# Causal attention on eight cores: the four PSUM banks of a head group made as one block, masks first, scores in alternate row halves

## The diff under test

It is in `late_order()`, in the functions that issue TensorE's products, and in which of the `pT` slots an exponential fills.

A phase of four banks (CMAX or CEXP of one group) becomes one block on TensorE. The block first waits until all four of its ring banks are free. It then issues four mask products, one per bank, each with a mask broadcast to two copies of 128 columns, so that one product of 256 columns takes the place of two of 128. Only then does it wait for the operands of the scores (`q_in`, `k_in`, or `shifted`), and issues eight score products that add to the masks: for each pair of banks i = 0, 1 and inside it o = 0, 1, so that neighbouring products use the two row halves in turn and write different banks. The banks of the narrow scores come first in both phases; for CEXP this swaps the order of before. Each bank is announced by its own last product.

Because a phase cannot be cut any more, `late_order()` puts all four items together where they had been spread between other items. Reductions and exponentials stay one instruction per bank. Their order on VectorE and ScalarE follows the list.

```diff
--- before.py
+++ after.py
@@ -631,6 +631,7 @@
 QSTEPS = Quantizer.STEPS
 NOT_ON_ACT = ("UP", "DOWN", "ROUT", "CMAX", "COUT", "XAPPLY", "XQUANT", "HQUANT", "KSTACK", "KREST", "QSTACKB")
+PAIRED = ("CMAX", "CEXP")
 WITHOUT_PE = ("XNORM", "XAPPLY", "XQUANT", "SIGMOID", "HQUANT", "KREST")
@@ -1208,20 +1209,22 @@
     tops = lambda q: [("CMAX", (0, q, j)) for j in range(4)]
-    exps = lambda q: [("CSHIFT", (0, q))] + [("CEXP", (0, q, j)) for j in range(4)]
+    exps = lambda q: [[("CSHIFT", (0, q))], [("CEXP", (0, q, j)) for j in range(4)]]
+    one = lambda items: [[x] for x in items]
+    flat = lambda lists: [x for items in lists for x in items]
     tokens, hidden, gates, down = token_items(1), hidden_items(1), gate_items(1), down_items(1)
     causal = causal_items(1)
     out = tokens[0:1] + [("CVAL", 1)] + tops(0) + tokens[1:3]
-    out += woven(tokens[3:], exps(0)) + tops(1)[0:2]
-    out += gates[0:5] + tops(1)[2:] + tops(2)[0:1] + gates[5:] + tops(2)[1:] + [("CVALUE", (0, 0))]
-    out += woven(hidden[0:8], exps(1) + exps(2)) + hidden[8:]
+    out += flat(woven(one(tokens[3:]), exps(0)))
+    out += gates[0:5] + tops(1) + gates[5:] + tops(2) + [("CVALUE", (0, 0))]
+    out += flat(woven(one(hidden[0:8]), exps(1) + exps(2))) + hidden[8:]
     centre, variance, r_in, r_out = recurrence_items(1)
-    out += down[0:3] + tops(3)[0:2] + down[3:] + [centre] + tops(3)[2:] + [variance, ("CVALUE", (0, 1)), ("CDEN", (0, 0))]
-    out += exps(3)[0:1] + [r_in] + exps(3)[1:3] + [r_out] + exps(3)[3:]
+    out += down[0:3] + down[3:] + [centre] + tops(3) + [variance, ("CVALUE", (0, 1)), ("CDEN", (0, 0))]
+    out += exps(3)[0] + [r_in] + exps(3)[1] + [r_out]
     centre, variance, natural, *stacks = query_items(1)
     out += [centre, ("CVALUE", (0, 2)), variance, ("CDEN", (0, 1)), natural, ("CVALUE", (0, 3)), ("CDEN", (0, 2))]
     out += stacks + [("CDEN", (0, 3))]
-    out += causal[0:8] + [("COUT", 0)] + causal[8:17] + norm_items(0, FINISH)[0:1] + causal[17:24] + norm_items(0, FINISH)[1:] + causal[24:]
+    out += causal[0:8] + [("COUT", 0)] + causal[8:17] + norm_items(0, FINISH)[0:1] + causal[17:26] + norm_items(0, FINISH)[1:] + causal[26:]
     return out + norm_items(1, FINISH) + [(kind, n) for kind in ("FINAL", "TOKENS") for n in range(B)]
@@ -1384,17 +1387,28 @@
                              src[:, k, h:h + 2, :].rearrange("p h r -> p (h r)"), identb)
             return ins
-        def masked(mask, diagonal, q, o, lhs, lhs_cols, rhs, rhs_cols):
+        def start_with_mask(o, mask, w, diagonal):
+            part = out[o][:, 0:2 * w].rearrange("p (i c) -> p i c", i=2)[:, :, diagonal:diagonal + P]
+            mm(part, identb, self.masks[:, mask, :].unsqueeze(1).broadcast_to([P, 2, P]), start=True, stop=False,
+               skip_group_check=True)
+        def scores(q, out, lhs, lhs_cols, rhs, rhs_cols):
             w = rhs_cols.stop - rhs_cols.start
-            rows = slice(64 * o, 64 * o + 64)
+            last = [None, None]
             for i in range(2):
-                mm(out[:, w * i:w * i + w], lhs[rows, 2 * q + i, lhs_cols], rhs[rows, 2 * q + i, rhs_cols],
-                   start=True, stop=False, skip_group_check=True)
-                c = w * i + diagonal
-                ins = mm(out[:, c:c + P], identb, self.masks[:, mask, :], start=False, stop=True, skip_group_check=True)
-            return ins
+                for o in range(2):
+                    rows = slice(64 * o, 64 * o + 64)
+                    last[o] = mm(out[o][:, w * i:w * i + w], lhs[rows, 2 * q + i, lhs_cols], rhs[rows, 2 * q + i, rhs_cols],
+                                 start=False, stop=True, skip_group_check=True)
+            return last
+        def both_made(last):
+            for x in last:
+                x.then_inc(self.made, 1)
         if kind == "WEIGHT":
             pe.wait_ge(self.weights.quantised, 2 if key < 2 else 4)
@@ -1457,24 +1471,27 @@
             ins = turn(self.Qn[n], 4 * int(kind == "QSTACKB"), 4)
         elif kind == "CMAX":
             q, j = rest
+            pe.wait_ge(self.masks_in, 2)
+            for o in range(4):
+                start_with_mask(o, BY_QUERY, *((P, 0) if o < 2 else (L, P)))
             pe.wait_ge(*((self.q_in_a, at["QSTACKA", n]) if q < 2 else (self.q_in_b, at["QSTACKB", n])))
             pe.wait_ge(self.k_in, at["KSTACK", (n, q // 2)])
-            if j < 2:
-                ins = masked(BY_QUERY, 0, q, j, self.Qu[n], slice(0, P), self.Ks[n], slice(0, P))
-            else:
-                ins = masked(BY_QUERY, P, q, j - 2, self.Qu[n], slice(P, L), self.Ks[n], slice(0, L))
+            both_made(scores(q, out[0:2], self.Qu[n], slice(0, P), self.Ks[n], slice(0, P)))
+            both_made(scores(q, out[2:4], self.Qu[n], slice(P, L), self.Ks[n], slice(0, L)))
+            return
         elif kind == "CSHIFT":
             pe.wait_ge(self.shift_split, 4 * self.group[n, rest[0]] + 4)
             ins = turn(self.Qn[n], 2 * rest[0], 2)
         elif kind == "CEXP":
             q, j = rest
+            for o in range(4):
+                start_with_mask(o, BY_KEY, P if o < 2 else L, 0)
             pe.wait_ge(self.shifted, at["CSHIFT", (n, q)])
-            if j < 2:
-                ins = masked(BY_KEY, 0, q, j, self.Ks[n], slice(0, P), self.Qs[n], slice(0, L))
-            else:
-                ins = masked(BY_KEY, 0, q, j - 2, self.Ks[n], slice(P, L), self.Qs[n], slice(P, L))
+            both_made(scores(q, out[0:2], self.Ks[n], slice(P, L), self.Qs[n], slice(P, L)))
+            both_made(scores(q, out[2:4], self.Ks[n], slice(0, P), self.Qs[n], slice(0, L)))
+            return
         elif kind == "CVALUE":
             q, i = rest[0], at["CVALUE", key] - 1
             pe.wait_ge(self.exped, at["CEXP", (n, q, 3)])
@@ -1571,7 +1588,7 @@
             i = at["CVALUE", (n, q)] - 1
             if j == 0 and i >= 2:
                 act.wait_ge(self.made, self.place[self.values[i - 2]])
-            dst, w = (self.pT[i % 2][:, j, :], KCH) if j < 2 else (self.pT[i % 2][:, 2, L * (j - 2):L * (j - 1)], L)
+            dst, w = (self.pT[i % 2][:, j - 2, :], KCH) if j >= 2 else (self.pT[i % 2][:, 2, L * j:L * j + L], L)
             activation(dst, src[:, 0:w], ACT.Exp).then_inc(self.exped, 1)
         elif kind == "CVALUE":
             copy(self.accS[n][:, rest[0], :], src[:, 0:L]).then_inc(self.acc_out[n], 1)
@@ -1760,18 +1777,21 @@
                                          start=True, stop=True)
                 for kind, key in order:
-                    if kind in WITHOUT_PE:
+                    if kind in WITHOUT_PE or (kind in PAIRED and key[2] > 0):
                         continue
                     if (kind, key) == late.values[0]:
                         pe.wait_ge(acc_zeroed, 2)
                     keep_warm(WAITS.get((kind, key), 0))
+                    keys = [key] if kind not in PAIRED else [key[0:2] + (j,) for j in range(4)]
                     if kind != "CVALUE":
-                        i = where[kind, key] - len(ring)
-                        if i >= 0:
-                            last = users[i]
-                            pe.wait_ge(late.freed[last[0]], late.at[last])
-                    late.pe(pe, kind, key, bank(kind, key) if kind != "CVALUE" else None)
+                        for k in keys:
+                            i = where[kind, k] - len(ring)
+                            if i >= 0:
+                                last = users[i]
+                                pe.wait_ge(late.freed[last[0]], late.at[last])
+                    out = None if kind == "CVALUE" else [bank(kind, k) for k in keys]
+                    late.pe(pe, kind, key, out if kind in PAIRED or kind == "CVALUE" else out[0])
             @block.scalar
             def _(act):
```

## The computation

```python
x = x + _L1_xattn_ref(ctx_1024, ctx_1024, _layernorm(x), Wk, Wv, Wq, Wo)

def _L1_xattn_ref(k, v, q, Wk, Wv, Wq, Wo):
    ...
    qp = qp / jnp.sqrt(jnp.asarray(D, qp.dtype))
    scores = jnp.einsum('bhqd,bhkd->bhqk', qp, kp)
    causal = jnp.tril(jnp.ones((Sq, Sk), dtype=bool))
    scores = jnp.where(causal[None, None, :, :], scores, -jnp.inf)
    attn = jax.nn.softmax(scores, axis=-1)
    out = jnp.einsum('bhqk,bhkd->bhqd', attn, vp)
    ...
    return out @ Wo.T
```

## The kernel as it stood

| | before |
|---|---|
| median of 3 runs | 409.94 us (406.40 to 410.12) |
| the profiled execution's own time | 411.86 us |
| its span, core 1, the slowest | 410.3 us |
| spans of the eight cores | 402.4 to 410.3 us |
| median of the cores of die 0, of die 1 | 407.0 us, 407.7 us |
| PE, DVE, ACT, POOL busy | 364.6, 239.2, 219.4, 79.4 us |
| TensorE clock granted, mean of core 1 | 0.875 |

### Profiler output for the unedited kernel

The page is one execution under the profiler, slowest core; times in us unless marked ns, Lnnn a source line. Parts: engine busy times, 40 slices in busy tenths (PEclk is TensorE's granted clock), DMA queues, the critical chain, the costliest instruction groups (busy, mean ns, idle before and its releaser), DMA issues. The chain is left out here.

```text
span 410.3 us, 9587 instructions; the slowest of 8 cores (402.4 to 410.3 us)
## 1 busy us (share of the span) xinstructions
PE 364.6 (89%) x3082; PEld 172.8 (42%) x3082; DVE 239.2 (58%) x581; ACT 219.4 (53%) x358; POOL 79.4 (19%) x150
## 2 busy tenths in 40 slices
PE   7579796699999899999988998998998998999794
PEld 2247664335433333334433333435354545543342
DVE  0656553667798788898699799324539122422021
ACT  1183243453277678787667786894243246033344
POOL 4074045164000020000306025001001011200000
PEclk9689898899999999999999999999568569665568
DMA  6994222101222100000000000000000000000000
GB/s 179 322 306 129 90 107 104 79 2 37 84 106 107 74 2 2 2 2 2 0 2 4 2 2 2 2 2 2 1 0 2 1 2 0 2 2 2 0 2 26
DMA packets 6672, 18.37 MB, mean 45 GB/s; under 512 B 912, under 2 KB 2912, under 8 KB 6624
## 3 DMA queue, kind: packets, MB, share of 16 engines
q1 hardware_dynamic: 6128, 17.59, 12.5%
q10 hardware_dynamic: 496, 0.16, 0.2%
HBM read 15.84 MB, written 1.90 MB: 43 GB/s over the span
## 5 line engine op out<-in xcount | busy, mean ns | idle before, releaser
L1101 DVE TENSOR_REDUCE mpart<-ring 128x1 f32<-128x401 f32 x256 | 134.6, 570 | 24.9 <-PE ring L894 23.1
L1059 ACT ACTIVATE pT<-sT 128x1024 f32<-128x1024 f32 (+1 forms) x104 | 104.7, 1023 | 19.4 <-PE sT L910 17.7
L894 PE MATMUL ring<-Kst,Qu 64*128 64x401 f16 x256 | 76.0, 336 | 4.7 <-DVE mpart L1101 3.2
L925 PE MATMUL acc<-pT,v 128*9 128x256 f32 (+1 forms) x832 | 64.2, 381 | 0.0
L894 PEld LDWEIGHTS ring<-Kst,Qu 64*128 64x128 bf16 x256 | 22.6, 93 | 61.0 <-issue 55.6
L910 PE MATMUL sT<-Qs,Kst 64*128 64x256 bf16 (+1 forms) x416 | 45.9, 272 | 0.1
L1396 PE MATMUL lring<-l_masks,identb 128*128 128x128 bf16 x128 | 34.0, 266 | 0.0
L1678 DVE TENSOR_REDUCE c_nmax<-lring 128x2 f32<-128x256 f32 (+1 forms) x32 | 17.5, 556 | 27.2 <-PE lring L1396 27.0
L1393 PE MATMUL lring<-Qs,Kst 64*128 64x256 bf16 (+1 forms) x64 | 20.2, 315 | 6.2 <-ACT Qs L1567 6.2
L1575 ACT ACTIVATE Kst<-lring 128x512 f32<-128x512 f32 (+1 forms) x32 | 15.7, 490 | 18.5 <-PE lring L1396 18.4
L910 PEld LDWEIGHTS sT<-Qs,Kst 64*128 64x128 f16 (+1 forms) x416 | 17.2, 95 | 12.6 <-issue 8.9
(11 more groups left out here) (342 smaller groups left out, 514.4 us busy)
## 6 DMA issues: line engine op xcount, KB each, us to landing
Kst<-kscr SPq DMA_DIRECT2D x32, 200.1 KB
xnat<-in_x_rows_dram SPq DMA_DIRECT2D x4, 512.0 KB, 12.3
xcols<-in_x_cols_dram SPq DMA_DIRECT2D x4, 512.0 KB, 13.3
ctxT<-in_ctx_cols_dram SPq DMA_DIRECT2D x2, 800.5 KB, 11.0
kscr<-khl SPq DMA_DIRECT2D x4, 400.2 KB
wt<-in_weights_dram SPq DMA_DIRECT2D x1, 576.0 KB, 15.2
cm<-in_const_mats_dram SPq DMA_DIRECT2D x1, 512.0 KB, 13.5
wp<-in_wp_dram SPq DMA_DIRECT2D x2, 256.0 KB, 10.5
```

Of the source, the lines that this page charges most:

```text
L894: mm(bank("UNIT", n)[:, 0:UCOL], Qu[b][64 * o:64 * o + 64, 2 * q + i, P * half:P * half + P], keys.Kst[b][64 * o:64 * o + 64, 2 * q + i, 4 ...
L925: ins = mm(acc[32 * i:32 * i + HD + 1, 0:L], keys.v9[b][0:r, kt, 4 * q + i, :], pT[s % PBUF][0:r, i % 2, L * (i // 2):L * (i // 2) + L], s ...
L1059: activation(pT[s % PBUF][0:r, :, :], sT[s % 2][0:r, :, :], ACT.Exp).then_inc(exp_done, 1)
L1101: v.tensor_reduce(mpart[gr % 2][:, half, 2 * i + o, c:c + 1], bank("UNIT", n)[:, 0:UCOL], AX.X, ALU.max)\
```

## Measured

The kernel now needs 8.0% less time.

| | before | after |
|---|---|---|
| median | 410.03 us (406.4 to 427.2, 4 runs) | 376.45 us (375.33 to 377.14, 4 runs) |
| the profiled execution's own time | 411.86 us | 376.41 us |
| span of the slowest core | 410.3 us, core 1 | 374.8 us, core 5 |
| spans of the eight cores | 402.4 to 410.3 us | 370.1 to 374.8 us |
| last stage, median of the eight cores | 122.9 us | 90.8 us |

The ratio is 0.9205 with an interval of 0.9141 to 0.927. Ratios are formed from undisturbed runs alone, medians from all, so a ratio is not always the quotient of the medians beside it.

The account below looks back on a forecast made before the run. TensorE's own row of work was taken to bound the last stage. Gains of 9.8 us in batch 1's chain and 15.0 in its attention sum to 24.8, giving 385 us against the 409.94 median, range 380 to 391.

Parts of the forecast that it names:

- rival B: Clock granted more: most of the 33.6 us at half clock would run at full; 7 us less, 378 us; chance 0.12.
- What a block costs: TensorE's masks and scores per block: 1.7 us at half clock, 0.95 at full, against 4.0 and 2.8.
- steps (1) to (5): Batch 1's chain, 285 to 348 us, from the first maxima to its attention: gain reaching 9.8 us at 348.55.
- step (1): Tokens: quantiser and exponentials' products end earlier, so the tokens' transposes start at 293.85, 5.6 us earlier.
- step (3): Hidden layer: quantiser ends at 312.8, its transposes start at 312.9, 7.9 us earlier than before.
- Its other sign: Last stage: the forecast fails if the first CEXP block's scores don't start 1 us earlier.
- step (5): Behind the centring product: maxima block 1.7 us against 2.2, recurrence's next step regains some 0.4; 9.8 us gained at 348.55.
- Waits for banks in batch 1's attention: From 348.55 us: four blocks wait for banks, 5.2 us together, in an attention that gains 15.0 us.
- Rival D: Readers take over fully, reading of four banks exposed between blocks: 400 to 406 us, chance 0.07; beyond 414, 0.04.
- the clock term of the sum: Batch 1's attention: durations at the clock of before, such as COUT 3.5 us, values and denominators 2.43 us.
- Rival A: Clock granted less: about 8 us of full-clock products on the path take twice as long, 393 us; chance 0.18.
- rival C: Score halves do not overlap: a block 1.4 us longer, on the path in 10 of 16, 399 us; chance 0.05.

Follow-up runs that it names:

- e7: Changed kernel with each block in two halves, each bank waited for by itself, second pair's masks behind first pair's scores: 372.31 us, stage 85.3 us.
- e6: Changed kernel plus 16 warm products (computing nothing used) ahead of blocks that wait for banks: 378.15 us, stage 88.8 us.
- e5: Changed kernel without the last stage's 28 warm products, which compute nothing that is used: 380.5 us, stage 94.2 us.
- e12: Changed kernel, but each bank's 256-column mask stands right ahead of its own two scores: 394.91 us, stage 103.7 us.
- e2: Changed kernel, but a pair of banks' scores go through one row half first, then the other: 380.42 us, stage 90.8 us.
- e11: Changed kernel, but one row half's scores for all four banks are issued before the other half's: 382.22 us, stage 91.7 us.
- e4: Changed kernel, but a block's masks are issued only after the wait for the scores' operands: 382.58 us, stage 96.9 us.
- e9: Half blocks of e7 plus 20 more warm products in waits its trace showed: 372.82 us, stage 82.2 us.

## Review

### Why the prediction was right or wrong, point by point

The direction and the mechanism held. The size did not: the forecast was 385 us with a range of its own from 380 to 391, and 376.45 us lies beside rival B (378), at the low end of the whole range. By the ratio (0.9205 of 409.94) it is 377.4, just inside it. Pieces of the chain, core 1 of before against core 5 of after, between the starts of the steps named:

| up to | predicted gain | measured |
|---|---|---|
| transposes of the tokens, after's L1429 | 5.6 | 5.6 |
| transposes of the hidden layer, L1438 | 2.3 | 3.6 |
| centring product, L1446 | 1.1 | 2.8 |
| the next, first block of batch 1's attention | 0.8 | 2.2 |
| output product of batch 1 (predicted to the last CVALUE) | 15.0 | 20.3 |
| the end | 0 | 0.1 |
| sum | 24.8 | 34.4 |

By the medians of the eight cores the sum is 32.1, since core 1 of before spent some 2.4 us more than others in the first piece. On the other seven cores that piece is 3.1 to 3.8 us longer than in after. So the 5.6 us, right to the tenth, hold for the core that was read and not for the kernel, and the agreement is partly luck: the rows came from an unusual core. To the last CVALUE alone the attention gained 46.5 - 26.9 = 19.6 us.

**What a block costs: right.** 0.97 and 1.70 us were measured for 0.95 and 1.7.

**Batch 1's chain, steps (1) to (5): the waits right, the gain too small.** Timeline of core 5 of after, the landmarks.

```profile
292.89 0.47 PE L1429 MATMUL lring<-cm,l_ytok 128*128 128x128 f32 x2 [1.26 <-DVE l_ytok L573]
297.73 1.12 DVE L1644 TENSOR_TENSOR q_t<-lring,q_t 128x352 f32<-128x352 f32 x2 [4.99 <-PE lring L1433]
304.04 0.93 DVE L556 TENSOR_REDUCE q_top<-l_h 128x22 f32<-128x352 f32 x2
310.59 0.86 PE L1438 MATMUL lring<-cm,l_h 128*128 128x128 f32 x6 [0.48 <-DVE l_h L573]
312.20 1.54 PE L1442 MATMUL lring<-l_hqT,l_wd 128*128 128x256 f32 x6 [0.74 <-ACT l_hqT L1561]
314.41 0.67 PE L1446 MATMUL lring<-xT,cm 128*128 128x256 f32 x2 [0.68 <-DVE xT L1651]
```

L1429 now waits for the quantiser alone, as step (1) said, and the hidden transposes for theirs, as step (3) said. The quantiser starts 304.04 - 297.73 = 6.3 us after the products that begin at L1644, where I had 306.4 - (305.07 - 5.6) = 6.9 and before it was 5.5: two more reductions and the wait for the first bank cost 0.8 us instead of 1.4. From L1438 to L1446 the trace shows 3.82 us, and core 1 of after shows what the same instructions take at half clock:

```profile
307.94 1.51 PE L1438 MATMUL lring<-cm,l_h 128*128 128x128 f32 x6 [0.71 <-DVE l_h L573]
310.06 2.90 PE L1442 MATMUL lring<-l_hqT,l_wd 128*128 128x256 f32 x6 [0.61 <-ACT l_hqT L1561]
313.63 0.77 PE L1446 MATMUL lring<-xT,cm 128*128 128x256 f32 x1 [0.68 <-DVE xT L1651]
```

5.69 us. Against the 6.59 of before that is a gain of 0.9, near the 1.1 predicted; the other 1.9 us are the clock.

Two waits in this stretch were not foreseen. The prediction called itself failed if waits appeared in front of the masks in the stretch of the quantisers, and they did: on core 5 the masks at 301.07, 304.26 and 306.95 us waited 1.53, 0.67 and 0.71 us for banks, 2.9 in all. They cost nothing there, since the hidden transposes behind them still waited last for the quantiser (0.48 us at L1438). Its other sign stayed away: counted from the stage's start, the first exponentials' scores start 1.8 us earlier (7.07 for 8.87). Behind the centring product the transposes of the last group waited 1.59 us for GpSimd's split of the maxima, with the recurrence's first product behind them in TensorE's order. That wait lies on the chain that ended last, and step (5) has no term for it.

**Waits for banks in batch 1's attention: right.** 5.6 us for a predicted 5.2. Rival D, that the readers take over fully, needed 15. The Trainium skill, "TensorEngine Tiling (Array Packing)", section "PSUM Bottleneck", warns of this; the trace agrees in kind, and e7 shows its price, 5.5 us of a stage of 90.8.

**The step that failed is the clock term of the sum.** The durations of DOWN, COUT, values, denominators and of the blocks from group 1 on were taken at before's clock, half for most of 362 to 396 us. I had the other case as rival B, at 0.12 of the chance. COUT (L1513) starts at 336.91 and takes 1.99 us instead of 3.73; all of 310.2 to 344.3 us is at full clock. Rival A, less clock than forecast, did not come: the stage's clock rose from 0.708 to 0.88 while TensorE's idle time rose. Its reasoning holds in part, as e6 shows. That the clock is worth microseconds by itself is shown by core 1 above (1.9 us), by e5 (3.4 us lost) and by e6 (2.0 us gained), each with the chain's own products unchanged.

For the attention an estimate can be made from the rows. Block 2, COUT, block 3 and the first exponentials' block were predicted at 1.3, 3.5, 1.7 and 1.7 us. At full clock they took 0.97, 2.15 (339.06 - 336.91), 0.97 and 0.97, which is 3.1 less. Values and denominators were predicted at 2.43 and took 1.32 (356.09 - 354.77), 1.1 less. Together this is 4.2 of the 4.6 us by which 19.6 exceeds 15.0. How the whole excess over 24.8, 7.3 us by the medians and 9.6 between the two cores, divides between the clock and the rest was not isolated. Nor do the runs show why the clock rose when TensorE had less to do.

**Alternation and overlap.** The cost taken for scores in two halves was right, its reason was only half right. I tied the overlap to the alternate order, and made "not overlapping" rival C (3.1 us a block). e12 comes to 3.04 without overlap, so the price of C was near; but e2 and e11 show that it is a mask on all rows between the halves, not the order of the halves, that would have brought it.

**Masks ahead of the operands: not priced by itself.** The sum took the masks as hidden in the chain's blocks of exponentials, from a wait of 0.82 us, and had no term for what their place is worth; e4 puts it at 6.1 us of the stage, clock included.

### What to carry to other kernels

Products that use part of the array's rows should be grouped, and products on all rows put ahead of the group: here two thirds of the gain came from one mask ahead of two scores, with no other change to the order. A block that waits for all of its banks at once pays for it, so wait for each bank where it is first written. When a change takes TensorE off the end of the chain, work out the sum at both clock levels before giving a range: the level is an outcome of the change, not a given.

### What the runs showed of the hardware

- Eight score products in the two row halves ran side by side in all three orders of issue tried, with nothing on all rows between them: 0.44 us for 1536 columns in after, e2 and e11, against 0.65 us in a row.
- A change from all rows to half rows costs about 0.1 us at either clock: 0.53 us for four masks of 0.11 each at full clock, 0.95 for four of 0.21 at half. What the 0.1 us is made of no run separates.
- The granted clock rose when TensorE had less to do (busy 364.6 to 316.7 us, mean in the stage 0.708 to 0.88). Without the 28 products of no use it was 0.833 (e5), with 16 more in the waits 0.945 (e6). In the half blocks, 20 more took it from 0.92 (e7) to 0.994 (e9).
- The last stage began anywhere from 276.8 to 288.0 us on single cores, with the same program ahead of it.
